# Placing the next image's float32 splits later among VectorE's shuffle-and-multiply steps

## The edit

Two things. On ScalarE the four roundings of the next image's x1 stand behind the convolution groups 1, 3, 5 and 7 of unit 4, where they stood behind 1, 3, 4 and 6. On VectorE all four `low` parts stand behind step 5 of `spin(i, 3)`, where the first stood behind step 1 and the other three behind step 2. No operation is added or taken away.

```diff
@@ -591,7 +591,6 @@
-        X_SPLITS = (1, 3, 4, 6)
@@ -1085,8 +1084,8 @@
-                        if u == 4 and nxt and j in X_SPLITS:
-                            high(i + 1, X_SPLITS.index(j))
+                        if u == 4 and nxt and j % 2:
+                            high(i + 1, j // 2)
@@ -1280,11 +1279,9 @@
                 if i != last_image:
-                    spin(i, 3, range(0, 2))
-                    low(i + 1, [0])
-                    spin(i, 3, range(2, 3))
-                    low(i + 1, [1, 2, 3])
-                    spin(i, 3, range(3, 16))
+                    spin(i, 3, range(0, 6))
+                    low(i + 1, range(4))
+                    spin(i, 3, range(6, 16))
```

## What the kernel has to compute

```python
residual = x
qkv = jnp.einsum('oc,bchw->bohw', w_qkv, x)
qkv_ms = jnp.concatenate([qkv, _aggreg(qkv, w_dw, w_pw)], axis=1)   # depthwise 5x5, then 8x8 groups
# in each head: q, k = relu(...); v1 = [v, ones]
vk = jnp.einsum('bhdn,bhen->bhde', v1, k)
out = jnp.einsum('bhde,bhen->bhdn', vk, q)
out = out[:, :, :-1] / (out[:, :, -1:] + EPS_ATT)
out = jnp.einsum('oc,bchw->bohw', w_proj, out)
# batch norm over all images, then + residual
```

## The kernel as it stood

| | |
|---|---|
| median of 3 runs | 2260.12 us (2259.99 to 2263.49) |
| profiled execution | 2263.49 us, span 2261.7 us |
| mean granted TensorE clock | 0.962 |
| PE busy | 2059.8 us (91%) |
| DVE (VectorE) busy | 1438.3 us (64%) |
| ACT (ScalarE) busy | 869.1 us (38%) |
| POOL (GpSimd) busy | 555.6 us (25%) |

### One profiled run, no edit

The page is one execution under the profiler, slowest core; times in us unless marked ns, Lnnn a source line. Parts: engine busy times, 40 slices in busy tenths (PEclk is TensorE's granted clock), DMA queues, the critical chain, the costliest instruction groups (busy, mean ns, idle before and its releaser), DMA issues. The chain is left out here.

```text
span 2261.7 us, 33698 instructions
## 1 busy us (share of the span) xinstructions
PE 2059.8 (91%) x13448; PEld 1519.7 (67%) x13448; DVE 1438.3 (64%) x2080; ACT 869.1 (38%) x1841; POOL 555.6 (25%) x483
## 2 busy tenths in 40 slices
PE   8999999999896999999999999999999999999810
PEld 7888898888774666666666666765766666666500
DVE  6667776678247765948667575685857659380452
ACT  5444544444443423423433332342343234234142
POOL 1223312231323312322312232232233223212000
PEclk9999999999998999999999999999999999999855
DMA  3220122220777766855865776586487568547588
GB/s 123 85 84 17 69 85 84 84 84 1 248 253 263 246 217 230 275 208 171 292 217 199 264 265 211 193 291 212 166 300 237 203 239 270 195 177 266 240 338 372
DMA packets 144475, 450.91 MB, mean 199 GB/s; under 512 B 7744, under 2 KB 106688, under 8 KB 120000
## 3 DMA queue, kind: packets, MB, share of 16 engines
q1 hardware_dynamic: 143168, 429.89, 53.4%
q10 hardware_dynamic: 1152, 18.87, 2.0%
HBM read 273.95 MB, written 174.78 MB: 198 GB/s over the span
## 5 line engine op out<-in xcount | busy, mean ns | idle before, releaser
L791 PE MATMUL cv<-work,wc 128*64 128x288 f32 x4608 | 624.3, 416 | 18.8 <-issue 13.8
L1153 POOL TENSOR_TENSOR wc<-taps 128x512 f32<-128x512 f32 x288 | 357.3, 1269 | 677.2 <-PE cv L791 669.8
L791 PEld LDWEIGHTS cv<-work,wc 128*64 128x64 f32 x4608 | 308.7, 137 | 262.3 <-issue 54.6
L1225 DVE SCALAR_TENSOR_TENSOR spun<-work,spun 128x1152 f32<-128x1152 f32 x240 | 349.3, 1460 | 0.0
L1219 DVE STREAM_SHUFFLE spun<-work 128x1152 f32<-128x1152 f32 x240 | 347.1, 1452 | 0.1
L1015 ACT ACTIVATE work<-cv 128x288 f32<-128x288 f32 x384 | 158.0, 411 | 481.5 <-PE cv L791 479.6
L770 PE MATMUL pj<-x1hi,w1hi 128*128 128x288 f32 x768 | 235.0, 306 | 4.9 <-DVE x1lo L1200 4.9
L993 ACT COPY work<-pj 128x288 f32<-128x288 f32 x384 | 154.4, 402 | 200.4 <-PE pj L772 200.4
L772 PE MATMUL pj<-x1hi,w1lo 128*128 128x288 f32 x768 | 227.8, 297 | 0.0
L771 PE MATMUL pj<-x1lo,w1hi 128*128 128x288 f32 x768 | 227.1, 296 | 0.0
L1259 DVE BATCH_NORM_STATS2 bnst<-q 128x6 f32<-128x384 f32 x96 | 48.1, 549 | 217.5 <-ACT q L1057 217.5
(11 more groups left out here) (128 smaller groups left out, 3380.1 us busy)
## 6 DMA issues: line engine op xcount, KB each, us to landing
work<-scratch_padded SPq DMA_DIRECT2D x48, 1306.0 KB, 6.9
scratch_padded<-work SPq DMA_DIRECT2D x48, 1300.0 KB, 7.7
work<-scratch_padded SPq DMA_DIRECT2D x48, 1299.5 KB, 10.4
scratch_phases<-work SPq DMA_DIRECT2D x96, 576.0 KB, 4.4
work<-scratch_phases SPq DMA_DIRECT2D x64, 576.0 KB, 5.6
x<-scratch_x SPq DMA_DIRECT2D x9, 2304.0 KB, 11.5
scratch_x<-xs SPq DMA_DIRECT2D x8, 2304.0 KB, 6.9
q<-scratch_phases SPq DMA_DIRECT2D x32, 576.0 KB, 5.3
```

Of the source, the lines that this page charges most:

```text
L791: mm = nc.tensor.matmul(cv[64 * b:64 * b + 64, j % 2, :PLANE], wc[:, 2 * j + b, dy].rearrange("p c o -> p (c o)"), window, start=(dy == 0) ...
L1153: op = nc.gpsimd.tensor_tensor(wc[:, blocks, dy], taps[:, u % 2, blocks, 0:DIM].rearrange("p g (c o) -> p g c o", o=1).to_broadcast([P, HB ...
L1225: nc.vector.scalar_tensor_tensor(out=spun[:, t % 2], in0=kc[:, piece], scalar=1.0, in1=spun[:, t % 2], op0=ALU.mult, op1=ALU.mult, accum_o ...
```

## Timing with the edit

Slower: a run takes 0.53% more time than it did.

The changed kernel takes 2272.81 us (median of 4 runs, 2271.04 to 2274.96), the kernel before 2260.05 us (median of 4): 12.8 us more by the medians. The ratio of the runs' times is 1.0053 (95% interval 1.0036 to 1.0070). The profiled execution took 2273.38 us, span 2271.6 us, mean granted clock 0.960; the span grew by 9.9 us.

The account below looks back on a forecast made before the run. TensorE was taken to set the pace, with VectorE almost as far behind; 2.2 us an image, six times, is 13 us, plus 1 to 2 for the first image: 2260 + 15 = 2275 us, 8 in 10 between 2264 and 2286.

Parts of the forecast that it names:

- The new wait: TensorE ahead of the next image's projection: waits 5.3 to 8.1 us, likeliest 7.1, for the first low part from VectorE.
- The later parts: Low parts after the first, on VectorE: one follows every 1.4 us and they keep up with TensorE.
- The wait that is given back: TensorE's wait for the masked product goes away, as TensorE arrives 7 us later and VectorE no later: 4.9 us given back.
- The clock: Behind TensorE's old wait 12 matmuls took 3.15 us instead of 1.68; the new wait brings the same, so it cancels.
- The strongest way not to be slower: New wait near 5.3 us without the clock falling: some 2.5 us an image back, about 2248 us; over 0.2% faster: 0.05.
- The size per image: New wait less the wait given back: 7.1 - 4.9 = 2.2 us an image, six times, 13 us.
- The first image: The image where the timing differs: adds some 1 to 2 us.
- ScalarE's later roundings: ScalarE's roundings of the next image's x1 move by little and are off the path; no size given.

## Afterwards

### Why the prediction was right, and which steps of it missed

It forecast 2275 us, from 2264 to 2286, and slower with 0.88; the kernel took 2272.8 us, 12.8 us more than before.

**Main cause.** VectorE works in program order, and the low parts of the next image's x1 (the float32 rests that TensorE's projection needs) now stand behind six shuffle-and-multiply steps instead of two and three. TensorE ends its convolutions at 1109.3 us in the image looked at and needs the first low part at once; it comes at 1116.1. This makes a wait of 6.9 us in six images and 4.6 in the first, 46.2 us in all. The wait for the masked product (the result of all 16 steps, which TensorE takes up in the next image), 31.5 us in all, disappears. That is 14.7 us more of waiting, and with what the lower clock cost behind these waits 16.3 us, beside 12.8 measured. With VectorE's part of the change alone the kernel took 2274.5 us, with ScalarE's alone 2265.6.

**The new wait.** It was forecast as 5.3 to 8.1 us, likeliest 7.1, from four more steps of 2.6 to 3.1 us and one split. The trace shows 6.92: the four steps took 11.9 us (1102.92 to 1114.81) and the split 1.3. The later parts kept up with the projection, as forecast: no second wait appears.

**The wait that is given back.** The forecast was that 4.9 us of waiting for the masked product would vanish, as TensorE comes 7 us later while VectorE's sum of work stays. It vanished: the product is ready at 1150.1 and TensorE takes it at 1156.2. The runs with other places of the low parts show that this is a transfer: with the low parts behind four steps 2.3 of the 4.9 us are left, behind five and six none, and behind eight each further microsecond counts in full (40.9 us more than behind six, of which 37.5 are waits and 3.0 the clock).

**The clock.** It was taken to cancel, as the lower level would follow the new wait as it had followed the old one. That held: it cost 12.8 us behind six waits before and 14.4 us behind seven after. The strongest way not to be slower that the prediction named, a wait near 5.3 us with no fall of the clock, did not come: the waits were 6.9 us, and the clock fell behind each of the seven, in the image looked at to 0.55 over 1113 to 1120 us.

**The size per image.** Forecast 2.2 us six times. In the trace five steady images take 192.9 us each before (983.46 to 1948.09 between the same matmuls) and 194.6 after (985.32 to 1958.25), 1.7 us more: 2.0 of wait less 0.15 of clock, the rest unassigned.

**Steps that missed.** The first image was given 1 to 2 us. Its wait grew from 2.2 to 4.6 us and the clock cost 1.7 us behind it, 4.2 us together. (In the profiled execution a wait earlier in the same image, ahead of anything the change moves, was 11.1 instead of 13.8 us and hid most of that.) So the sum came near partly by luck: the five steady images gave 8.3 us where 11 were forecast, the first 4.2 where 1 to 2 were. And ScalarE's later roundings were called off the path: alone, in the old order of VectorE, they cost 4.9 us (ratio 1.0021, 1.0012 to 1.0030), although the new wait that they make is only 0.16 us an image. Its profile has 1.2 us of such waits, 0.9 us more for the masked product and 1.4 us more lost to the clock behind it, 3.5 us in all; over the whole of stage 2 the clock cost 30.2 us against 25.0. Why it falls more often there was not settled. In the changed kernel this part shows no cost.

### What to carry to other kernels

When work is moved within an engine that serves two deadlines of another engine, read both waits: the total is what is left after the wait at one deadline has paid for the wait at the other, and a move that costs 6.9 us at one place can be worth only 2 in the end. Of the places tried here the best was the one where neither wait is long: the low parts behind four steps, with waits of 1.8 and 2.3 us, beat both the old order (behind two and three) and the new one (behind six), by 11 and 23 us. Count the clock behind a wait with the wait itself: it was worth 12.8 us in the kernel before and 4.9 with four steps.

### What the runs showed of the hardware

- The clock doesn't answer to a wait's length alone. Equal waits of 4.89 us were followed by losses of 1.5 and 2.7 us in turn from image to image, and of six waits of 2.3 us three were followed by the lower level and three not. The Trainium skill ("TensorE: Matmul & The Clock Gate", What's actually happening) says that the clock has only two levels and that the number of matmuls at the lower one varies from run to run of the same kernel. The two levels are what these traces show (0.50 from 1344 to 1347 us, 1.00 from 1347 to 1350 in the kernel before); with one profiled execution of each kernel, they do not show the variation from run to run.
- Two-input float32 work on VectorE and GpSimd's multiplications slow each other. Four low parts (float32 subtractions) took 5.15 us where GpSimd was idle in the kernel after, and 7.79 us beside it with the low parts behind four steps; GpSimd's three multiplications took 5.84 us there instead of 4.23. The Trainium skill ("SBUF — State Buffer", Who interferes with whom) says that a VectorE instruction with two SBUF inputs contends with a GpSimd instruction that reads SBUF, and the traces agree. In the changed kernel the low parts fell clear of it in six of seven images: all 28 took 37.8 us instead of 47.2, most of the 12.5 us by which VectorE's busy time went down while the kernel got slower.
- A wait can be put down to "issue" although another engine ended it: all seven waits of the changed kernel are, and only the two timelines side by side (the first low part ready at 1116.1 us, TensorE's start at 1116.26) and the runs with other places of the low parts show whose they are.
